# Window attention: the softmax sums and the division are taken from 32x32 blocks transposed on VectorE, and the output projection contracts two full chunks

### What does this kernel compute?

```python
x = x + _L0_attn_ref(_layernorm(x), W_qkv, W_out)      # the part that the change touches
x = x + _L0_ffn_ref(_layernorm(x), ...)                # top 2 of 8 routed experts and 2 shared ones
x = x + _L1_attn_ref(_layernorm(x), ...)               # full attention over 1024
x = x + _L1_ffn_ref(_layernorm(x), ...)                # Sinkhorn gates, experts of 256x256

def _L0_attn_ref(x, W_qkv, W_out):
    ...
    scores = jnp.einsum('bhsd,bhtd->bhst', q, k) * SCALE
    scores = scores + _window_mask(S)[None, None]
    weights = jax.nn.softmax(scores, axis=-1)
    out = jnp.einsum('bhst,bhtd->bhsd', weights, v)
    out = jnp.transpose(out, (0, 2, 1, 3)).reshape(B, S, D_MODEL)
    return out @ W_out
```

### What was edited?

Before, ScalarE copies the output bank of a tile to `o`, a matmul with `sum_rows` (128 x 128, a one in each head's sum row) repeats every head's sum over the head's 32 rows, VectorE takes the reciprocal of that bank in two halves of 256 columns and multiplies, and the projection contracts four chunks of 128 rows, of which 64 rows are heads and the rest meets zero rows of `wo`. After, the V products are written to the bank in blocks of 32 columns. VectorE transposes the bank in 32x32 blocks, which puts a head's 16 values and its sum side by side for each query, takes the reciprocal of 16 sums a row, multiplies 256 values a row, and transposes those back into two full chunks of 128 rows. The projection contracts these two. The sum matmuls, ScalarE's copy of the output bank and the memset of `wo` are gone, and the load of `wo` is eight transfers in place of four. VectorE's part stands at places 2 and 6, each between the two units of a pair of scores.

```diff
     Q = P // 2
+    QB = P // R
+    HO = NU // 2
     with phase(nc) as (e, semaphore, begin):
...
         wqkv = sb("wqkv", [P, KD, 3 * D])
-        wo = sb("wo", [P, NU, D])
+        wo = sb("wo", [P, HO, D])
         ident_bf = sb("ident_bf", [P, P], BF16)
...
         head_rows = sb("head_rows", [P, HP])
-        sum_rows = sb("sum_rows", [P, P])
         xn = [sb(f"xn{s}", [P, D]) for s in range(2)]
...
         probT = [sb(f"probT{k}", [P, HU, P]) for k in range(2)]
-        o = [sb(f"o{s}", [P, NU, P]) for s in range(2)]
-        rsum = sb("rsum", [P, NU, P])
-        on = [sb(f"on{s}", [P, NU, P]) for s in range(2)]
+        oT = sb("oT", [P, QB * NU, R])
+        rsum = sb("rsum", [P, QB * NU])
+        onT = sb("onT", [P, QB * NU, DH])
+        on = [sb(f"on{s}", [P, HO, P]) for s in range(2)]
...
             sp.dma_start(wqkv[:], g.ins["L0_attn_W_qkv"].rearrange("(k p) n -> p k n", p=P)).then_inc(wqkv_in, 16)
-            sp.wait_ge(wo_zero, ONE + 1)
+            wo_rows = g.ins["L0_attn_W_out"].rearrange("(k c m i d) n -> k i m d c n", k=KD, c=HO, i=HP, d=DH)
             for j in range(HU):
-                src = g.ins["L0_attn_W_out"].rearrange("(k m i d) n -> k i d m n", k=KD, i=HP, d=DH)[j // HP, j % HP]
-                sp.dma_start(wo[R * j:R * j + DH], src).then_inc(w_in, 16)
+                for m in range(2):
+                    at = R * j + DH * m
+                    sp.dma_start(wo[at:at + DH], wo_rows[j // HP, j % HP, m]).then_inc(w_in, 16)
             sp.wait_ge(zero_set, ONE + 1)
...
             nc.gpsimd.memset(zero[:], 0.0).then_inc(zero_set, 1)
-            nc.gpsimd.memset(wo[:], 0.0).then_inc(wo_zero, 1)
             nc.gpsimd.memset(mask0[:], 0.0)
             nc.gpsimd.memset(mask1[:], 0.0)
-            nc.gpsimd.memset(head_rows[:], 1.0)
             for part in xnT:
...
             nc.gpsimd.memset(kT[0][:, :, 0:WIN], 0.0).then_inc(tails_zero, 1)
-            link(nc.gpsimd.memset(sum_rows[:], 0.0))
+            link(nc.gpsimd.memset(head_rows[:], 1.0))
             for h in range(2):
...
                                              pattern=[[DH, HP]], channel_multiplier=-1))
-            sr = sum_rows[:].rearrange("p (j r) -> p j r", j=HU)
-            link(nc.gpsimd.affine_select(out=sr, in_=sr, compare_op=ALU.not_equal, fill=1.0, base=-DH,
-                                         pattern=[[-R, HU], [0, R]], channel_multiplier=1))
             nc.gpsimd.tensor_copy(ident_bf[:], g.ident[:]).then_inc(consts_set, 1)
...
             if c >= 1:
-                uses += [(1, "project", -1, 0), (3, "sum", -1, 1), (5, "project", -1, 1)]
+                uses += [(1, "project", -1, 0), (5, "project", -1, 1)]
             if c < NP - 1:
                 uses += [(1, "x", 1, 0), (2, "q", 1, 0), (4, "k", 1, 0), (5, "v", 1, 0), (6, "v", 1, 1)]
-            if 0 <= c < NP:
-                uses.append((7, "sum", 0, 0))
             return sorted(uses, key=lambda use: use[0])
...
 
-            def inverse(bank, n):
-                some = slice(n * NU // 2, (n + 1) * NU // 2)
-                nc.vector.reciprocal(rsum[:, some], bank[:].rearrange("p (m q) -> p m q", m=NU)[:, some]).then_inc(rsum_ready, 1)
-
-            def over_sums(r, c, n, shift, s):
+            def over_sums(r, c, shift, s):
 
                 i = 2 * r + c + shift
-                inverse(b_m[turn(c, n) % 2], 1)
-                dve.wait_ge(rsum_ready, ONE + 4 * i + 2 * s + 2)
-                nc.vector.tensor_tensor(on[s][:], o[s][:], rsum[:], ALU.mult).then_inc(on_ready, 1)
+                dve.wait_ge(out_done, ONE + UP * i + NU * (s + 1))
+                nc.vector.transpose(oT[:].rearrange("p a r -> p (a r)"), b_o[s][:]).then_inc(oT_ready, 1)
+                dve.wait_ge(oT_ready, ONE + 2 * i + s + 1)
+                nc.vector.reciprocal(rsum[:], oT[:, :, DH]).then_inc(rsum_ready, 1)
+                dve.wait_ge(rsum_ready, ONE + 2 * i + s + 1)
+                nc.vector.tensor_tensor(onT[:], oT[:, :, 0:DH], rsum[:].unsqueeze(2).broadcast_to([P, QB * NU, DH]),
+                                        ALU.mult).then_inc(onT_ready, 1)
+                dve.wait_ge(onT_ready, ONE + 2 * i + s + 1)
+                nc.vector.transpose(on[s][:].rearrange("p c (b r) -> p b c r", b=QB),
+                                    onT[:].rearrange("p (b c m) d -> p b c (m d)", b=QB, c=HO)).then_inc(on_ready, 1)
 
...
                         shifted(r, c, place)
-                    for n, (at, kind, shift, s) in uses:
-                        if kind == "sum" and at == place - 1:
-                            over_sums(r, c, n, shift, s)
-                    if place == 0 and c >= 1:
-                        over_sums(r, c - 1, len(between(c - 1)) - 1, 0, 0)
+                    if place == 2 and c >= 1:
+                        over_sums(r, c, -1, 1)
+                    if place == NU + 2 and 0 <= c < NP:
+                        over_sums(r, c, 0, 0)
                     if place == 0 and c < NP - 1:
...
                                                     ALU.subtract).then_inc(x_rest, 1)
-                        elif kind == "sum":
-                            dve.wait_ge(sum_done, ONE + 2 * i + s + 1)
-                            inverse(bank, 0)
                         elif kind == "project":
...
                                      ACT.Copy).then_inc(probT_ready, 1)
-
-            def outputs(r, c, s):
-                i = 2 * r + c
-                act.wait_ge(out_done, ONE + UP * i + NU * (s + 1))
-                if c > 0:
-                    act.wait_ge(on_ready, ONE + 2 * i + s - 1)
-                nc.scalar.activation(o[s][:], b_o[s][:].rearrange("p (m q) -> p m q", m=NU), ACT.Copy).then_inc(o_ready, 1)
 
...
                         weights(r, c, place)
-                    if place == 2 and c >= 1:
-                        outputs(r, c - 1, 1)
-                    if place == NU + 2 and 0 <= c < NP:
-                        outputs(r, c, 0)
                     for n, (at, kind, shift, s) in uses:
...
                  "v": lambda: pe.wait_ge(v_ready, ONE + 2 * i + s + 1),
-                 "sum": lambda: pe.wait_ge(on_ready, ONE + 2 * i + s + 1),
                  "project": lambda: pe.wait_ge(x_ready, ONE + 2 * i + s + 1)}[kind]()
...
                     last.then_inc(v_done, 1)
-                elif kind == "sum":
-                    pe.wait_ge(o_ready, ONE + 2 * i + s + 1)
-                    nc.tensor.matmul(bank[:], sum_rows[:], o[s][:], start=True, stop=True).then_inc(sum_done, 1)
                 else:
                     pe.wait_ge(on_ready, ONE + 2 * i + s + 1)
-                    for m in range(NU):
+                    for m in range(HO):
                         last = nc.tensor.matmul(bank[:, 0:D], on[s][:, m, :], wo[:, m, :],
-                                                start=(m == 0), stop=(m == NU - 1))
+                                                start=(m == 0), stop=(m == HO - 1))
                     last.then_inc(y_done, 1)
...
                     if c > 0:
-                        pe.wait_ge(o_ready, ONE + 2 * i + s - 1)
+                        pe.wait_ge(oT_ready, ONE + 2 * i + s - 1)
                 pe.wait_ge(probT_ready, ONE + n + 1)
+                dst = b_o[s][:].rearrange("p (b m r) -> p b m r", b=QB, m=NU)
                 for j in range(HU):
                     for h in range(2):
-                        last = nc.tensor.matmul(b_o[s][R * j:R * (j + 1), P * m + Q * h:P * m + Q * (h + 1)],
-                                                v[c % 2][:, 2 * s + h, 2 * NU * (j // HP) + HP * m + j % HP, :], probT[u % 2][:, j, half(h)],
+                        last = nc.tensor.matmul(dst[R * j:R * (j + 1), 2 * h:2 * h + 2, m, :],
+                                                v[c % 2][:, 2 * s + h, 2 * NU * (j // HP) + HP * m + j % HP, :],
+                                                probT[u % 2][:, j, half(h)].rearrange("p (b r) -> p b r", b=2),
                                                 start=True, stop=True)
```

More of the change, by code:

```diff
@@ L213, in window_attention @@
         probT = [sb(f"probT{k}", [P, HU, P]) for k in range(2)]
-        o = [sb(f"o{s}", [P, NU, P]) for s in range(2)]
-        rsum = sb("rsum", [P, NU, P])
-        on = [sb(f"on{s}", [P, NU, P]) for s in range(2)]
+        oT = sb("oT", [P, QB * NU, R])
+        rsum = sb("rsum", [P, QB * NU])
+        onT = sb("onT", [P, QB * NU, DH])
+        on = [sb(f"on{s}", [P, HO, P]) for s in range(2)]
         zero = sb("zero", [P, D])
         zero_set, cleared = sem("zero_set"), sem("cleared")
-        w_in, wo_zero, const = sem("w_in"), sem("wo_zero"), sem("const")
+        w_in, const = sem("w_in"), sem("const")
         wqkv_in, w_hi, w_cut, x_rest = sem("wqkv_in"), sem("w_hi"), sem("w_cut"), sem("x_rest")
@@ L228, in window_attention @@
             "s_done", "max_ready", "ex_ready", "prob_ready", "probT_done", "probT_ready", "out_done")]
```

(6 more changed lines are left out.)

### Where does the old version spend its time?

One profiled execution on the slowest core, in us unless ns is written; L12 is line 12 of the kernel. 1 busy time (PEld: TensorE's weight loads), 2 busy tenths in 40 slices (PEclk: granted clock), 3 DMA queues, 4 the chain that ended last, 5 costly groups with the idle time before them and its releaser, 6 DMA issues. The chain is left out here.

```text
span 2925.5 us, 49732 instructions
## 1 busy us (share of the span) xinstructions
PE 2332.4 (80%) x17258; PEld 1412.3 (48%) x17259; DVE 1681.5 (57%) x2614; ACT 1018.2 (35%) x1925; POOL 357.1 (12%) x431
## 2 busy tenths in 40 slices
PE   3898888753698999999799669899999999945051
PEld 2666666552584555555487553333333333315041
DVE  4776777541242333333266338789888988747842
ACT  2444444211230000000022223667677777731010
POOL 2000000016200000000134420000000000020034
PEclk9999999656799999999999886899999999975576
DMA  6000000135512111111232589454546453021034
GB/s 202 2 0 0 0 0 0 51 125 191 187 43 87 33 35 36 33 35 36 86 101 86 201 236 82 37 50 38 48 36 53 37 48 27 2 67 52 0 115 144
DMA packets 218149, 193.26 MB, mean 66 GB/s; under 512 B 117482, under 2 KB 193938, under 8 KB 215986
## 3 DMA queue, kind: packets, MB, share of 16 engines
q1 hardware_dynamic: 203058, 140.34, 24.8%
q0 software_dynamic: 12672, 34.62, 3.8%
q10 hardware_dynamic: 2304, 16.78, 1.6%
HBM read 109.62 MB, written 81.79 MB: 65 GB/s over the span
## 5 line engine op out<-in xcount | busy, mean ns | idle before, releaser
L1650 DVE TENSOR_REDUCE ga_nmax<-banks 128x1 fp32r<-128x1024 f32 x512 | 621.3, 1221 | 122.6 <-PE banks L1721 121.0
L1680 ACT ACTIVATE ga_probT<-banks 128x512 f32<-128x512 f32 x1024 | 553.8, 597 | 251.6 <-PE banks L1734 207.9
L1721 PE MATMUL banks<-a_ks,a_qs 48*128 48x512 f32 x1024 | 397.8, 476 | 65.3 <-DVE ga_nmax L1650 19.9
L1734 PE MATMUL banks<-a_qs,a_ks 49*128 49x512 f32 x1024 | 392.8, 465 | 7.8 <-DMA a_qs<-ga_max_rows 7.1
L1750 PE MATMUL banks<-ga_probT,a_v 128*32 128x256 f32 (+1 forms) x3840 | 334.6, 422 | 6.2 <-ACT ga_o L1686 6.2
L1721 PEld LDWEIGHTS banks<-a_ks,a_qs 48*128 48x128 f32 x1024 | 166.3, 201 | 289.0 <-DVE ga_nmax L1650 164.3
L1183 PE MATMUL banks<-m_w,rb_xT 128*128 x576 | 288.8, 624 | 0.0
L1030 PE MATMUL banks<-sh_xnT,sh_w 128*128 128x512 f32 x768 | 188.7, 403 | 45.7 <-DVE sh_w L943 23.7
L1165 ACT ACTIVATE rb_silu<-banks 128x512 f32<-128x512 f32 x72 | 43.0, 597 | 516.2 <-PE banks L1183 516.2
L1030 PEld LDWEIGHTS banks<-sh_xnT,sh_w 128*128 128x128 f32 x768 | 148.3, 195 | 82.4 <-issue 52.3
L1734 PEld LDWEIGHTS banks<-a_qs,a_ks 49*128 49x128 f32 x1024 | 161.4, 195 | 29.5 <-ACT ga_probT L1680 19.0
(11 more groups left out here) (288 smaller groups left out, 3479.2 us busy)
## 6 DMA issues: line engine op xcount, KB each, us to landing
sh_xnT<-xnT_parts ACTq DMA_DIRECT2D x16, 1024.0 KB, 4.9
sorted_rows<-wa_zero SPq DMA_DIRECT2D x1, 9216.0 KB, 28.9
rb_xb<-sorted_rows POOLq DMA_DIRECT2D x72, 128.0 KB, 2.3
sorted_out<-rb_yb SPq DMA_DIRECT2D x72, 128.0 KB, 1.7
xnT_parts<-np_parts SPq DMA_DIRECT2D x8, 1024.0 KB, 4.5
m_w<-in_L_ffn_rw_dram SPq DMA_DIRECT2D x2, 4096.0 KB
values<-pg_v SPq DMA_DIRECT2D x16, 512.0 KB, 2.7
a_v<-values SPq DMA_DIRECT2D x16, 512.0 KB, 11.2
```

Source lines behind the costliest of these rows:

```text
L1650: nc.vector.tensor_reduce(nmax[b % 2][:, at:at + 1], slot[:], axis=AX.X, op=ALU.max, negate=True).then_inc(use_read, 1)
L1680: nc.scalar.activation(probT[k % SETS][2 * h + n][:], b_t[w % RING][:], ACT.Exp, scale=SCALE).then_inc(exp_ready, 1)
L1721: return nc.tensor.matmul(slot[:, HALF * kh:HALF * (kh + 1)], qs[a][rows, n, P * q:P * (q + 1)], ks[a][rows, n, HALF * kh:HALF * (kh + 1)] ...
L1734: nc.tensor.matmul(b_t[w % RING][:], ks[a][rows, 2 * gp + n, P * kt:P * (kt + 1)], qs[a][rows, 2 * gp + n, HALF * hf:HALF * (hf + 1)], sta ...
```

### How fast was the old version?

| what | value |
|---|---|
| time, median of 3 runs | 2931.27 us |
| profiled execution: its span, first to last instruction | 2925.5 us |
| first and last sum matmul of the window attention (L544) | 77.0 and 549.2 us |
| TensorE / its weight loads / VectorE / ScalarE busy, 300 to 400 us | 89.03 / 66.71 / 70.21 / 45.82 us |
| granted TensorE clock, 300 to 400 us | 0.96 |
| DMA share, 300 to 400 us | 0.00 |

### What did the forecast say?

TensorE was taken to set the pace of the window attention; 6.5 us a step off less 2.8 back leaves 3.7, 57 us over 15.5 steps, or 2874 us, with slower transposes and lagging phases 2878 us, range 2858 to 2902 us.

### What happened to the run time?

The edit saved 3.0% of the run time.

| | before | after |
|---|---|---|
| time, median of 4 runs each | 2928.96 us (2924.62 to 2938.2) | 2839.68 us (2834.31 to 2849.48) |
| ratio, with 95% interval | | 0.9702 (0.9674 to 0.9731) |
| profiled execution: span | 2925.5 us | 2837.9 us |
| last projection matmul of the window attention begins | 557.2 us | 474.5 us |
| 14 steps of the window attention, first to last of the loop | 428.87 us, 30.63 each | 361.72 us, 25.84 each |

The kernel is 3% faster, 89 us by the medians and 87.6 us by the spans, and the forecast range, which ended at 2858 us, missed it. Of the 87.6 us, 82.7 lie before the last projection matmul of the window attention. The other 4.9 us come off code that the change doesn't touch. The 14 steps are counted from the first of ScalarE's copies to `o` (76.27 to 505.14 us) before, and from the first transpose (75.88 to 437.60 us) after.

A forecast was written before the change was run, and what follows sets the result against it.

The forecast's parts named there:

- the waits: TensorE's waits for the divided outputs before the two projections: 38.8 us over 16 steps, 2.4 us a step, would go.
- The terms on TensorE's path: Window attention, TensorE: sum matmuls, half of each projection and waits for the division removed, 6.5 us a step.
- the sum matmuls: Four sum matmuls of 0.595 us leave TensorE in each window attention step, 2.1 us with their overlap.
- the halved projection: Four of eight matmuls leave each of two projections in a window attention step, 2.0 us a step.
- The give-back: VectorE's chain between a pair's two units delays the next scores: 6.4 us mask to mask, some 2.8 us a step back.
- The step that failed: Window attention: 3.7 us a step remain, taken over 15.5 steps of 30.5 us, 57 us in all.
- slower transposes: VectorE's transposes in the window attention slightly slower than elementwise operations; with later phases, moves 2874 to 2878 us.
- later phases that lag: Phases behind the window attention don't all move up; with slower transposes, moves 2874 to 2878 us.
- The rival, transposes at the reciprocal's pace: VectorE transposes out of a bank take 1.75 us per 256 columns: loss of 4.3 us a step, 2998 us; slower 0.04.

### Why the direction was right and the size too small

**The main cause of the outcome is the end of TensorE's waits for the division.** The old kernel divided with two reciprocals of 256 columns, 1.75 us each, between a sum matmul and the projection, and TensorE waited 38.8 us for them. With every reciprocal cut to 16 columns and all else of the old kernel kept, the window attention's last projection began at 491.9 us in place of 557.2: 65.3 us, where the whole change brings 82.7 (474.5 us). Those 65.3 us hold more than the waits, and that is what the forecast missed: in the 14 steps of the loop 36 us went with the waits and 14 us with stretches of lower clock, 17 us went at the end of the window attention, and the loop began 2 us later.

**The terms on TensorE's path were right in kind and close in size, in part because errors cancel.** The forecast took 2.1 us a step for the sum matmuls, 2.0 for the halved projection and 2.4 for the waits, 6.5 us, and gave 2.8 back, 3.7 us in all. A step at full clock went from 29.5 to 25.52 us, 4.0 us: 6.1 less, and 2.1 back.

- The waits were worth 2.6 us: with the reciprocals cut to 16 columns, that much went, all of it in the two stretches of a step that hold a projection.
- The projection's matmuls were worth 1.73 us, by what came back when the changed kernel was given four again. Taken alone from the old kernel they were worth only 1.0 us a step at full clock, as the next stretch of the step grew by 0.7 us, with a new wait of TensorE for VectorE in it. The window attention's end moved by 25.2 and 30.5 us in these two runs, where 2.0 us a step make 32.
- The sum matmuls weren't tried alone. The two stretches that had held them took 1.75 us less in the kernel with its chain behind the pair of scores than in the kernel before.

**The give-back is real and was put too high.** The forecast said that a chain of 1.9 us between two units of scores would stretch two places of each step to 6.4 us, where TensorE would have been through in 4.8. They take 6.10. The chain measured 1.94 us, but operations around it overlap at their ends: `ex`, the scores less their maximum, began at 307.18 and the transpose at 307.79, 0.61 us later, though `ex` lasts 0.69. With the chain moved behind both units the wait is gone, those places take 4.94 and 5.2 us, a step takes 2.1 us less (23.45 in the mean), and the window attention ends 41.4 us earlier. So the change as made gives 2.1 us a step back and not 2.8.

**The step that failed: 3.7 us a step were taken off an average step of 30.5 us as if nothing else were in it.** The 30.5 us held 1.1 us a step of lower clock, and the steps at the end were longer than the average; both shrank with the waits, and the forecast had no term for either. Here is the whole account of the 87.6 us between the two spans:

```
forecast, 15.5 steps x 3.7 us                                        57.4
14 loop steps at full clock, 29.55 - 25.52 = 4.03 in place of 3.7      4.6
14 loop steps, low clock: 428.87 - 14 x 29.55 = 15.2 before,
                          361.72 - 14 x 25.52 = 4.4 after             10.7
the last steps: 52.06 - 36.90 = 15.2, where 1.5 x 3.7 = 5.6 was in     9.6
start of the loop (76.27 - 75.88)                                      0.4
later phases, code unchanged                                           4.9
sum                                                                   87.6
```

- **The clock.** Before, the granted clock of TensorE was 0.96 of full in the mean from 80 to 430 us, in short drops to the lower of its two levels (1.2 in place of 2.4 GHz), and after it was 0.98. With short reciprocals in the old kernel it was 1.00, with the sum matmuls and the whole projection still there. With the projection alone halved, which left the waits for the division at 39.1 us, it was 0.97. What TensorE did before a drop: in the kernel before the ten drops from 80 to 520 us each began within 0.7 us of the start of the same projection of a step, the one that comes after a wait of 1.2 us for the probabilities and one of 1.1 us for the division. The Trainium skill, in "TensorE: Matmul & The Clock Gate", section "A second HAM failure mode: psum-queue depth-cycling", tells of a kernel whose short idle times between groups of matmuls made the clock swing between its two levels, at a price in throughput. By that rule a wait costs more than its length, and the run with short reciprocals agrees: 2.6 us a step went with the waits and 1.0 us with the clock. The order of all six traces agrees too. Within the 14 steps of the loop the lower clock stood for 34.1 and 23.9 us in the two kernels that wait for the division, for 13.7 and 3.4 us in the two that wait 1.00 us for `ex` (the changed kernel, and the same with four projection matmuls), and for 3.4 and 0 us in the two without either wait. But kernels with the same waits differ by 10 us, with one trace each, so the waits aren't all that decides how often the clock drops; what else does is open. In the changed kernel each of two drops made a step 27.7 us long in place of 25.5.
- **The end of the window attention.** There TensorE has less other work to fill the division with. In the timeline of the kernel before the two last divisions stand bare, and the projections behind them run at the lower clock:

```profile
539.76 3.37 DVE L365 RECIPROCAL wa_rsum<-banks 128x256 f32<-128x256 f32 x2 [2.25 <-PE banks L544]
...
544.01 3.52 PE L548 MATMUL banks<-wa_wo,wa_on 128*128 128x256 f32 x8 [2.69 <-DVE wa_on L372]
...
549.88 3.37 DVE L365 RECIPROCAL wa_rsum<-banks 128x256 f32<-128x256 f32 x2 [1.43 <-PE banks L544]
...
554.12 3.58 PE L548 MATMUL banks<-wa_wo,wa_on 128*128 128x256 f32 x8 [4.28 <-DVE wa_on L372]
```

  In the kernel after, the last one is a chain of 1.9 us and the halved projection (four records):

```profile
471.70 0.70 DVE L363 STREAM_TRANSPOSE wa_oT<-banks 128x512 f32<-128x512 f32 x1
...
473.78 1.39 PE L528 MATMUL banks<-wa_wo,wa_on 128*128 128x256 f32 x4 [2.45 <-DVE wa_on L370]
```

  The last steps, from the output of the fifteenth pair on, got 15.2 us shorter, 9.6 more than 1.5 steps at the forecast's 3.7 us. That this is the division's doing shows in the old kernel with short reciprocals, where the same stretch got 17.1 us shorter.
- **The later phases** moved up by 4.9 us more than the window attention did, and this part is luck. The lead of the changed kernel was 82.4 us at the first shared expert, 79.6 us at the start of the second attention and 90.0 us at its last reduction, in code that is the same. In the four other kernels the phases behind the window attention gave 3.0 to 15.2 us of its lead back. Most of that wandering goes with the clock in the second attention. From its first to its last score reduction it took 778 us with 126 us at the lower clock in the changed kernel, 789 with 132 in the kernel before, 790 to 800 with 158 to 173 in three others, and 802 with 174 in the one with the chain behind the pair. Why the clock differs there was not tried.

The forecast of 2878 us took 4 us more off the gain, for slower transposes and later phases that lag. The transposes weren't slower, and later phases that lag were right in four traces of five, though not in the one of this result. Without the 4.9 us the kernel would still be at about 2846 us (an estimate: 2928.96 less the 82.7 us of the window attention), below the range's lower end of 2858, so the miss isn't theirs.

**The rival, transposes at the reciprocal's pace, didn't come about.** The forecast's strongest way to a slower kernel was 3.5 us for a transpose of 512 columns. It takes 0.706 us and the one of 256 columns, from SBUF, 0.445, so 1.02 ns for each column between them, against 0.691 us for an elementwise operation of 512. The Trainium skill says in "Vector Engine (DVE) Microarchitecture Reference", section 3.8, "The reshape front-end and per-opcode configuration", that the 32x32 transpose sustains one element a cycle in each lane. The trace agrees with it in that a transposed column costs nearly what an elementwise one does, 1.02 against 1.04 ns.

### What carries over to other kernels?

Here a wait of the engine that sets the pace was worth more than its length, as the engine's clock dropped with it: read the granted clock of the stretch beside the waits, and compare steps with the clock up before a term is taken off an average step. What a piece of work is worth depends on what waits next to it: the same half of the projection was worth 1.0 us a step in the old schedule and 1.7 in the new. Count the first and last steps apart, since the division, in part hidden in the loop, stood bare there. And when work moves off one engine onto another, look at which operations it stands between: the same 1.94 us of VectorE cost 2.1 us a step in the middle of a pair of scores and nothing seen behind it.

### What did the runs show of the hardware?

- VectorE's reciprocal in float32 took 1.75 us for 256 columns and 0.25 us for 16, so 6.2 ns a column ((1752 - 253) / 240, both out of PSUM), six times an elementwise product (0.425 us for 256 columns, 0.691 for 512, so 1.04 ns a column). The Trainium skill, in "VectorE: DVE Perf Modes", section "Walkthrough: the 8-slice pipeline in each mode", says that a reciprocal is an iterative divide with a repeat count of 8. The runs agree that it is much dearer by the column.
- A float32 transpose of 32x32 blocks out of a PSUM bank took 0.706 us for 512 columns, hardly more than an elementwise operation of that size (0.691 us).
- TensorE's mean granted clock from 80 to 430 us went with the waits more than with the amount of work: at nearly the same busy time it was 0.96 (308.40 us busy, the kernel before) and 0.98 (307.52 us, the changed kernel), and it was 1.00 with 330.90 us busy under short reciprocals. It isn't the waits alone: with 309.89 us busy and the changed kernel's waits it was 1.00 in the run with four projection matmuls.
